# A pre-norm attention and mixture-of-experts layer on 8 cores: second norm on ScalarE, projection bias on VectorE, x loaded two tiles ahead, expert biases spread by TensorE

**Profile.** The page is one execution under the profiler, slowest core; times in us unless marked ns, Lnnn a source line. Parts: engine busy times, 40 slices in busy tenths (PEclk is TensorE's granted clock), DMA queues, the critical chain, the costliest instruction groups (busy, mean ns, idle before and its releaser), DMA issues.

```text
span 1931.1 us, 34826 instructions; the slowest of 8 cores (1900.2 to 1931.1 us)
## 1 busy us (share of the span) xinstructions
PE 1667.4 (86%) x10327; PEld 803.0 (42%) x10327; DVE 1085.8 (56%) x1943; ACT 731.6 (38%) x1247; POOL 695.0 (36%) x518
## 2 busy tenths in 40 slices
PE   5999978999888799977999987603999999999997
PEld 2444433444334344333444433202454544444443
DVE  5655676655666645666664567621555554555553
ACT  3236652335554233656333655200222222222221
POOL 0101333200344300134210035333666665766664
PEclk9999998999998999999999999756999999999999
DMA  9824669921799962187541786894999999999999
GB/s 283 198 80 68 167 144 149 145 85 39 130 153 162 167 105 73 45 120 131 126 100 50 232 156 126 156 98 80 188 190 188 191 187 165 189 193 192 188 187 139
DMA packets 102812, 278.37 MB, mean 144 GB/s; under 512 B 16280, under 2 KB 32936, under 8 KB 102480
## 3 DMA queue, kind: packets, MB, share of 16 engines
q0 software_dynamic: 56560, 129.33, 40.8%
q1 hardware_dynamic: 41280, 129.12, 31.9%
q10 hardware_dynamic: 4800, 17.69, 4.2%
HBM read 175.85 MB, written 142.88 MB: 165 GB/s over the span
## 4 chain that ended last, share of the span: by engine, by line
PE 58%; DMA 12%; DVE 12%; issue 9%; ACT 6%; POOL 1%; DVEq 1%; ACTq 0%; SPq 0%; POOLq 0%
PE pk L452 21%; PE pk L703 20%; DMA xg<-ln2s,idxt 6%; PE pk L476 5%; PE pk L518 4%; PE pk L683 3%; DMA tab<-ent,ridx 3%; DMA x<-x 2%; ACT r L1137 2%; DVE x L816 2%; DVE st L728 2%; PE pk L441 2%; DVE q L809 1%; DVE st L729 1%; ACT r L1139 1%
## 5 line engine op out<-in xcount | busy, mean ns | idle before, releaser
L703 PE MATMUL pk<-wall,xT 128*128 x2272 | 517.9, 381 | 1.9 <-ACT xT L1253 1.7
L452 PE MATMUL pk<-wkv,lnx 128*128 128x512 bf16 x2048 | 482.6, 389 | 41.9 <-DVE vt L767 19.5
L317 POOL TENSOR_TENSOR x<-x,bp_bc 128x1024 f32<-128x1024 f32 x64 | 154.5, 2414 | 696.7 <-DMA x<-x 696.5
L1080 DVE SCALAR_TENSOR_TENSOR z<-pk,scr,z 128x512 f32<-128x512 f32 x284 | 213.0, 750 | 268.3 <-PE pk L703 267.3
L1253 ACT COPY xT<-pk 128x1024 bf16<-128x1024 bf16 x142 | 143.7, 1012 | 501.5 <-PE pk L683 498.7
L703 PEld LDWEIGHTS pk<-wall,xT 128*128 128x128 bf16 x2272 | 216.5, 98 | 240.4 <-issue 41.3
L452 PEld LDWEIGHTS pk<-wkv,lnx 128*128 128x128 bf16 x2048 | 194.7, 99 | 263.6 <-issue 60.0
L518 PE MATMUL pk<-mt,q 128*128 128x512 bf16 x1024 | 246.2, 395 | 52.5 <-DVE x L816 39.4
L398 POOL DMA_INDIRECT out<-z,idxt x142 | 226.7, 1596 | 173.7 <-DVE z L1080 148.6
L1116 ACT ACTIVATE sq<-pk 128x512 f32<-128x512 f32 x256 | 151.7, 592 | 330.7 <-PE pk L452 253.2
L476 PE MATMUL pk<-lnx,wq 128*128 128x512 bf16 x1024 | 250.7, 391 | 0.0
(11 more groups left out here) (103 smaller groups left out, 1394.0 us busy)
## 6 DMA issues: line engine op xcount, KB each, us to landing
x<-x SPq DMA_DIRECT2D x128, 512.0 KB, 8.7
out<-x SPq DMA_DIRECT2D x64, 512.0 KB, 9.0
scr_we<-ew POOLq DMA_DIRECT2D x32, 512.0 KB
ln2s<-nrm SPq DMA_DIRECT2D x64, 256.0 KB
wall<-scr_we ACTq DMA_DIRECT2D x8, 2048.0 KB, 19.9
stage<-wkvT SPq DMA_DIRECT2D x8, 1024.0 KB, 14.2
xg<-ln2s,idxt POOLq DMA_INDIRECT x142, 11.4
out<-z,idxt POOLq DMA_INDIRECT x142, 12.4
```

Source lines behind the costliest of these rows:

```text
L317: eng.tensor_tensor(x2[v % NX2], x2[v % NX2], bp_bc, op=ALU.add).then_inc(g_bp, 1)
L452: inst = eng.matmul(bank, lnx[ch][:, dt * CH + m * 128:dt * CH + (m + 1) * 128], wkv[:, dt * 2 * D + fc * 512:dt * 2 * D + (fc + 1) * 512] ...
L703: inst = eng.matmul(pk[(j % 3) * 2 + oc], xT[j % 2][:, dt * 128:(dt + 1) * 128], wall[:, bass.ds(off + (oc * DT + dt) * 1024, 1024)].bitca ...
L1080: inst = eng.scalar_tensor_tensor(s, pk[(j % 3) * 2 + oc], scr[:, j:j + 1], s, op0=ALU.mult, op1=ALU.add)
```

**Starting point.**

- median of 3 runs (lowest to highest): 1933.49 us (1931.57 to 1996.03)
- the profiled execution's own time: 1932.66 us
- its span, slowest of 8 cores: 1931.1 us (cores 1900.2 to 1931.1)
- busy: PE / DVE / ACT / POOL: 86% / 56% / 38% / 36%
- q multiply (L809, DVE), x128: 885 ns mean
- bf16 square and exp pieces (L1116, ACT), x256: 592 ns mean
- experts' stage, 1350 to 1931 us: PE busy 548.11 of 581.00 us
- 1260 to 1300 us: PE busy 1.94 of 40.00 us

**Computes.**

```python
# x: (32, 2048, 1024); one core has 4 sequences of 2048 rows
def attn(x):                        # 16 heads of 64
    q, k, v = split(x @ W_qkv.T)
    q = exp(-0.5 * q**2); k = exp(-0.5 * k**2)
    kv = einsum('bhnd,bhne->bhde', k, v); k_sum = k.sum(axis=2)
    z = 1.0 / (einsum('bhnd,bhd->bhn', q, k_sum) + 1e-06)
    out = einsum('bhnd,bhde,bhn->bhne', q, kv, z)
    return out @ W_proj.T + b_proj
def ffn(x):                         # 8 experts, the best 2 of each row
    logits = x @ gate_w.T + gate_b
    gate = softmax(logits with all but the top 2 at -inf)
    return sum_e gate[e] * (x @ expert_w[e] + expert_b[e])
x = x + attn(layernorm(x))
x = x + ffn(layernorm(x))
```

**Patch.** The second norm moves from VectorE to ScalarE, as an activation with scale 1/std and bias -mean/std (VectorE negates the mean, ScalarE multiplies it by 1/std). The bias addition moves from GpSimd to VectorE. The x tiles of the second stage are loaded two tiles ahead, not three. The transpose of the next sequence's first tile comes one tile sooner. The expert biases, before loaded as a broadcast to 128 partitions (2 MB), are loaded as 8 rows and spread by 16 matmuls and 16 copies of ScalarE. The load of expert 6's weights is issued with that of expert 5.

```diff
     # SyncE
         def store(v):
-            eng.wait_ge(v_n2, v + 1)
+            eng.wait_ge(a_n2, v + 1)
 ...
         def p_step(v):
             if v > 0:
                 store(v - 1)
-            if v + 3 < TT:
-                load_x2(v + 3)
+            if v + 2 < TT:
+                load_x2(v + 2)
 ...
         eng.wait_ge(p_45, 48 * B)
         eng.wait_ge(d_ecast, 16)
-        eng.dma_start(ebb, scr_eb.partition_broadcast(128)).then_inc(d_eb, 16)
+        eng.dma_start(ebr, scr_eb.rearrange("o (e n) -> (o e) n", e=E)).then_inc(d_eb, 16)
     # GpSimd
-        def add_bias(v):
-            eng.wait_ge(d_x2[v % NX2], 16 * (v // NX2 + 1))
-            eng.tensor_tensor(x2[v % NX2], x2[v % NX2], bp_bc, op=ALU.add).then_inc(g_bp, 1)
         def p_step(v):
-            if v + 2 < TT:
-                add_bias(v + 2)
             if v >= 9:
                 scatter(v - 9 if v < TT - 1 else v - 8)
     # TensorE
                     p_step(v)
-                    if b + 1 < B and (ch, m) == (NCH - 2, TPC - 1):
+                    if b + 1 < B and (ch, m) == (NCH - 2, TPC - 2):
                         tr1((b + 1) * NT)
 ...
+        eng.wait_ge(d_eb, 16)
+        for n in range(2 * E):
+            if n < 4:
+                eng.wait_ge(a_sq, n_sq)
+                eng.wait_ge(a_ln, 32 * B)
+            else:
+                eng.wait_ge(a_eb, n - 3)
+            eng.matmul(pk[n % 4], ident[0:E, n // 2:n // 2 + 1].broadcast_to([E, 128]),
+                       ebr[:, n % 2 * 512:(n % 2 + 1) * 512], start=True, stop=True).then_inc(p_eb, 1)
     # VectorE
+        def add_bias(v):
+            eng.wait_ge(d_x2[v % NX2], 16 * (v // NX2 + 1))
+            if v == 0:
+                eng.wait_ge(d_cf, 48)
+            eng.tensor_tensor(x2[v % NX2], x2[v % NX2], bp_bc, op=ALU.add).then_inc(v_bp, 1)
         def resid(v):
 ...
-            stats(x2[v % NX2], st2, mv2, v, v_s2)
-        def norm2(v):
-            eng.wait_ge(a_r2, v + 1)
 ...
-            eng.tensor_scalar(nrm2_of(v), x2[v % NX2], scalar1=mv2[...], scalar2=rs2[...],
-                              op0=ALU.subtract, op1=ALU.mult).then_inc(v_n2, 1)
+            stats(x2[v % NX2], st2, mv2, v, v_a2)
+            eng.wait_ge(v_a2, v + 1)
+            eng.tensor_scalar(nm2[:, v % 4:v % 4 + 1], mv2[:, (v % 4) * 2:(v % 4) * 2 + 1],
+                              scalar1=-1.0, scalar2=None, op0=ALU.mult).then_inc(v_s2, 1)
 ...                                    # first stage, among the next sequence's tiles
                     p_first((b - 1) * NT + 11 + t)
+                    if t < TPC:
+                        add_bias((b - 1) * NT + 12 + t)
 ...                                    # second stage
                         p_first(v - 1)
+                    if b + 1 < B and (ch, m) == (NCH - 2, TPC - 1):
+                        evac1((b + 1) * NT)
                     q_mul(i - 1)
+                    add_bias(v)
                     q_mul(i)
                     if (ch, m) != (0, 0):
                         p_last(v - 1)
-                    if b + 1 < B and (ch, m) == (NCH - 2, TPC - 1):
-                        evac1((b + 1) * NT)
 ...
         for v in range(TT - 5, TT):
             p_first(v)
+            if v + 1 < TT:
+                add_bias(v + 1)
     # ScalarE
         def rstd2(v):
             rstd(mv2, rs2, v, v_s2, a_r2)
+            eng.wait_ge(a_r2, v + 1)
+            rs, nb = rs2[:, v % 4:v % 4 + 1], nb2[:, v % 4:v % 4 + 1]
+            chain(eng.activation(nb, nm2[:, v % 4:v % 4 + 1], AF.Identity, scale=rs))
 ...                                    # the waits of norm2, as before
+            eng.activation(nrm2_of(v), x2[v % NX2], AF.Identity, bias=nb, scale=rs).then_inc(a_n2, 1)
 ...
-        load_experts((5,))
+        load_experts((5, 6))
 ...
         rstd2(TT - 1)
-        load_experts((6,))
         evac2(TT - 1)
 ...
+        for n in range(2 * E):
+            eng.wait_ge(p_eb, n + 1)
+            eng.copy(ebb[:, n * 512:(n + 1) * 512], pk[n % 4]).then_inc(a_eb, 1)
```

More of the change, by code:

```diff
@@ L114, in build @@
     rs2 = bump("rs2", [128, 4], F32, 16)
+    nm2 = bump("nm2", [128, 4], F32, 16)
+    nb2 = bump("nb2", [128, 4], F32, 16)
     lg = bump("lg", [128, 32], F32, 128)
@@ L141, in build @@
     ebb = eb8.bitcast(BF16)
+    ebr = at("ebr", [E, O], BF16, q_at + (NZ - 1 - NX2) * 4096)
     z = [at(f"z{i}", [128, D], F32, x2_at + i * 4096 if i < NX2 else q_at + (i - NX2) * 4096)
@@ L178, in build @@
     p_g, p_rk, p_cnt, p_er = sem("p_g"), sem("p_rk"), sem("p_cnt"), sem("p_er")
-    p_tab, p_tb, p_e = sem("p_tab"), sem("p_tb"), sem("p_e")
+    p_tab, p_tb, p_e, p_eb = sem("p_tab"), sem("p_tb"), sem("p_e"), sem("p_eb")
     v_seq, v_ini, v_wkv = sem("v_seq"), sem("v_ini"), sem("v_wkv")
@@ L183, in build @@
     v_kz, v_kvb, v_ks, v_kvt = sem("v_kz"), sem("v_kvb"), sem("v_ks"), sem("v_kvt")
-    v_mul, v_45, v_s2, v_n2 = sem("v_mul"), sem("v_45"), sem("v_s2"), sem("v_n2")
+    v_mul, v_45, v_s2, v_a2 = sem("v_mul"), sem("v_45"), sem("v_s2"), sem("v_a2")
+    v_bp, a_n2 = sem("v_bp"), sem("a_n2")
     v_lg, v_ed, v_oh, v_rk, v_ent = sem("v_lg"), sem("v_ed"), sem("v_oh"), sem("v_rk"), sem("v_ent")
@@ L189, in build @@
     a_qx, a_ln, a_r, a_t2 = sem("a_qx"), sem("a_ln"), sem("a_r"), sem("a_t2")
-    a_r2, a_ed, a_tb = sem("a_r2"), sem("a_ed"), sem("a_tb")
-    g_bp = sem("g_bp")
+    a_r2, a_ed, a_tb, a_eb = sem("a_r2"), sem("a_ed"), sem("a_tb"), sem("a_eb")
     def kt_of(u):
@@ L289, in sync_program @@
         eng.wait_ge(v_wkv, 8)
-        for v in range(3):
+        for v in range(2):
             load_x2(v)
@@ L353, in gpsimd_program @@
                       gwT_d.rearrange("(t p) n -> p t n", p=128)).then_inc(d_gw, 16)
-        eng.wait_ge(d_cf, 48)
-        add_bias(0)
-        add_bias(1)
         for b in range(B):
@@ L698, in tensor_program @@
                 eng.wait_ge(v_45, 48 * B)
-                eng.wait_ge(a_ln, 32 * B)
-                eng.wait_ge(a_sq, n_sq)
+                eng.wait_ge(a_eb, 2 * E)
             for oc in range(2):
@@ L753, in evac1 @@
             eng.wait_ge(p_t1, u + 1)
-            if t == 0 and u > 0:
-                eng.wait_ge(p_q, 32 * (u // NT))
+            if t < 2 and u >= NT:
+                eng.wait_ge(p_q, 32 * (u // NT) - (24 if t == 0 else 0))
             eng.tensor_copy(
@@ L809, in q_mul @@
             eng.tensor_tensor(s, s, r_s[i % 2], op=ALU.mult).then_inc(v_mul, 1)
+        def add_bias(v):
[3 more added lines that the diff above has]
+            eng.tensor_tensor(x2[v % NX2], x2[v % NX2], bp_bc, op=ALU.add).then_inc(v_bp, 1)
         def resid(v):
-            eng.wait_ge(g_bp, v + 1)
+            eng.wait_ge(v_bp, v + 1)
             for oc in range(2):
@@ L906, in p_first @@
                 place(NC - 2)
-            norm2(v)
         def p_last(v):
@@ L1085, in vector_program @@
         eng.wait_ge(v_tab, 4)
-        eng.wait_ge(d_eb, 16)
+        eng.wait_ge(a_eb, 2 * E)
         bias(0)
@@ L1148, in rstd2 @@
             rstd(mv2, rs2, v, v_s2, a_r2)
+            eng.wait_ge(a_r2, v + 1)
+            rs, nb = rs2[:, v % 4:v % 4 + 1], nb2[:, v % 4:v % 4 + 1]
+            chain(eng.activation(nb, nm2[:, v % 4:v % 4 + 1], AF.Identity, scale=rs))
+            if v >= TT - 2:
+                eng.wait_ge(v_mul, 8 * NC)
+            elif v >= NN2:
+                eng.wait_ge(p_t2, v - NN2 + 1)
+                eng.wait_ge(d_ln[v % NN2], 16 * (v // NN2))
+            eng.activation(nrm2_of(v), x2[v % NX2], AF.Identity, bias=nb, scale=rs).then_inc(a_n2, 1)
         def load_experts(which):
@@ L1240, in scalar_program @@
         rstd2(TT - 1)
-        load_experts((6,))
         evac2(TT - 1)
         score(NC - 1)
+        eng.wait_ge(p_45, 48 * B)
+        for n in range(2 * E):
+            eng.wait_ge(p_eb, n + 1)
+            eng.copy(ebb[:, n * 512:(n + 1) * 512], pk[n % 4]).then_inc(a_eb, 1)
         for j in range(2 * J):
```

**Effect.** The kernel now needs 2.9% more time.

The changed kernel takes 1994.1 us (median of 4 runs, 1980.2 to 2018.5), the kernel before 1933.51 us. The ratio is 1.029, with a 95% interval of 1.021 to 1.037: it is slower, where 1912 us were forecast. Executions in which the cores of one half of the chip ran at a lower granted clock than the others, or which took over 1.5% longer than the fastest of their kernel, are left out of the ratios; for the changed kernel 1980.2, 1989.0 and 1999.2 us count.

The account below looks back on a forecast made before the run. TensorE was taken to bound both large stages. Of 55 us of waits 20 go, less 13 for ScalarE leaves 7; with 12 between the stages and 2 from sooner transposes, 21 us gained: 1912 us, range 1875 to 1955.

Parts of the forecast that it names:

- ScalarE's term: Query steps: ScalarE, at 7 of some 8.3 us, gains about 1.3 us a tile; costs 0.3 us in some 44 steps, 13 us.
- VectorE's gain: From 250 to 1200 us: VectorE loses the norm and reciprocal-root waits; 20 of TensorE's 55 us of waits go.
- the estimate: VectorE, per tile: the bias addition, two operands of 1024 f32, takes 1.1 to 1.4 us.
- Between the stages: Scatters no longer behind the last x tile, nor competing with the 2 MB broadcast: 12 of 67 us gained.
- The way to slower that was named: VectorE waits for later x tiles, ScalarE over-full in query steps: 1 us on 64 tiles, 1985 us; slower by over 2%: 0.15.
- The sooner transposes: Next sequence's first tile, transposed one tile sooner: 2 us gained.

**Why the prediction was wrong.**

**The main cause.** The second norm on ScalarE makes the kernel slower. With the norm alone put back on VectorE, and all else of the change kept, the kernel took 0.998 of the time before (0.993 to 1.003); with the whole change it takes 1.029 (1.021 to 1.037); with the norm alone moved in the kernel before it took 2015 and 2021 us against 1956. The loss lies in the 44 query steps (from the first residual addition of a sequence, of the projection to x, to its twelfth: TensorE there computes the next queries while a tile is projected and normed): 481.1 us before and 537.3 after on one core, 465.1 with the norm put back. All eight cores agree: 475 to 488 us before, 535 to 553 after, 463 to 493 with the norm put back, 555 to 567 with the norm alone moved.

**The step that failed** is ScalarE's term. The prediction put ScalarE's work at 7 us of a query step of 8.3 us, so that 1.3 us more would just fill it and cost 0.3 us a step, 13 us in all. The step was longer and ScalarE emptier: 481.1 / 44 = 10.9 us, with 285.0 / 44 = 6.5 us of ScalarE's work. Yet the norm cost 72.2 / 44 = 1.64 us a step, more than its own work (64.3 / 44 = 1.46 us). So the balance of work was the wrong measure. ScalarE idles while it waits for VectorE's statistics (4.29 us in one step of the timeline), and VectorE idles while it waits for ScalarE's reciprocals (3.98 us in the same step). The norm went into that closed loop, ahead of both reciprocals, and it and its product took 1.74 us of that loop. VectorE's wait for the reciprocals shows it: 89.4 us before, 217.1 with the change, 64.1 with the norm put back. In the program before, nothing stood between the root and the reciprocals in ScalarE's queue, and the norm had its place on VectorE, beside them.

The Trainium skill, in "Perfetto Trace Analysis", section "Identifying the Most-Contended Engine", finds the engine to relieve by occupancy, and its section "Optimizing Scalar/DVE Operations" says that work may go from VectorE to ScalarE if VectorE is saturated. VectorE was busy 316.1 of 481.1 us in these steps and ScalarE 285.0; neither was saturated, so that condition was not met, and the move lost.

**How far the place was shown to matter.** Two useless passes of 512 elements, put on ScalarE where it waits for VectorE's statistics, cost 0.42 us for each us of their work in the query steps, the norm in its place 1.12 (0.39 and 1.08 in the medians of the eight cores). That is evidence for the loop, and against the view that ScalarE's work counts in full wherever it stands; the time of the whole with these passes, 1.05 of the kernel before, does not decide between the two. But no place was found in which the norm itself is free: with the norm put behind the second reciprocal of the step, TensorE waited for it before its transposes, and the query steps took 533.5 us; with the transposes moved too, TensorE waited at the gate for the copy behind the norm, and they took 553.0 us. Whether a deeper rearrangement would free it stays open.

**VectorE's gain was real, but did not last.** The prediction expected 20 us of TensorE's waits to go and the multiplies to shorten once GpSimd adds no bias. The multiplies did: from a mean of 836 ns and a longest of 3278 to 690 and 694 ns. With the norm put back, TensorE's idle time in the query steps fell from 82.8 to 68.0 us and the steps by 16.0 us (11.0 in the median of the eight cores). But from 60 to 1300 us, the first and second stages together, its waits before the projections, denominators and transposes were 82.6 us on that core, against 76.4 before: the 20 us are not there. The stretches from a sequence's twelfth residual to the next sequence's first grew by 13.3 us in the median, with VectorE waiting there 23.2 us for x tiles in place of 10.9 on that core. So the whole came out even; what made those stretches longer was not tested. The bias addition took 1.22 us on VectorE, within the 1.1 to 1.4 us of the estimate; the norm took 1.24 us on ScalarE and the product 0.29, against 1.3 us together.

**Between the stages** 12 us were expected, from scatters that no longer stand behind the last x tile. The time from the last residual to the first expert block did fall, from 71.7 to 55.3 us, with one round of scatters of 15.64 us in the chain in place of two of 21.67 and 22.75. But the last four tiles took 49.4 us instead of 28.9, since VectorE waited 22.4 us for x tiles, one of which took 33.62 us to land. On this core the two make a loss of 4.1 us; in the median of the eight cores their sum fell from 102.9 to 98.0 us, a gain of 5 us. In its sum the prediction put nothing for the later x tiles.

**The way to slower that was named**, an x tile loaded later that holds VectorE up, with ScalarE over-full, at 1 us a tile, is not the cause. With x three tiles ahead again the kernel took 1.027 of the time before (1.020 to 1.033). In the query steps of the changed kernel VectorE waited for no x tile on the core shown, and at most 3.8 us on any; its long wait in those of the second sequence was for ScalarE's reciprocal (51.7 us). Nor was ScalarE over-full: busy 349.3 of 537.3 us. That 1985 us lay near the 1994 us measured is luck (and 64 us on 1933 make 1997, not 1985, unless the 12 us between the stages are taken off).

The sooner transposes were not tried alone. TensorE's wait for the first copy of a sequence, 5.9 us in all before, is no longer among its waits after, but its wait ahead of the same transposes, for a copy on ScalarE, went from 7.3 to 16.4 us; 2 us of gain were expected, and whether there was any is open.

**What to carry to other kernels.**

Before work moves to an engine with idle time, follow one step around: what waits, in order, behind the place where the new instruction will stand, and does the engine's idle time come from waiting for those same waiters? If it does, the idle time is part of a loop, and the new work can add to the loop in full, as the norm did here (1.64 us a step for 1.46 us of work) on an engine that was busy 59% of the stretch. Where a change has several parts, run the suspected part alone and undone: here one part lost 72 us in the query steps while the rest won 16 us there. And follow a gain to the end of the kernel: those 16 us were not in the total.

**What was not expected of the hardware.**

GpSimd's additions stretched VectorE's multiplies more than their mean tells: the longest query multiply took 3278 ns with the additions on GpSimd (2347 ns each in the median) and 694 ns without, at nearly the same median (691 and 692 ns). Durations in ns (shortest, median, longest) of the multiply before and after, and of the addition on GpSimd:

```profile
L809 DVE TENSOR_TENSOR q<-q,r x128: 677/691/3278, 165.7 to 1220.9; 128x512 bf16<-128x512 bf16 x128
```

```profile
L813 DVE TENSOR_TENSOR q<-q,r x128: 678/692/694, 165.5 to 1272.9; 128x512 bf16<-128x512 bf16 x128
```

```profile
L317 POOL TENSOR_TENSOR x<-x,bp_bc x64: 2333/2347/3117, 69.9 to 1240.2; 128x1024 f32<-128x1024 f32 x64
```

In the trace before, all 9 multiplies of over 2 us began while an addition ran and ended 0.5 to 0.6 us after it; the 115 that met no addition took at most 694 ns. The Trainium skill, "SBUF — State Buffer", section "SBUF: two separate sides", says that a VectorE instruction with two SBUF inputs and a GpSimd instruction that reads SBUF hold a shared port pair in turn, each for its whole length. The trace agrees: the longest multiply began 0.40 us into an addition of 3.12 us and ended 0.56 us after it.

An x tile of 512 KB took 33.62 us to land near the end, 16 us behind the issue of two loads of expert weights of 2 MB each (the change issues expert 6's with expert 5's), where 12.13 us were seen before. With the norm put back the last x tile, behind the same two loads, took 40.0 us. Whether those loads are the reason was not tested.
